# Another order for the unmasked five-batch attention items, and the row maxima split on their bits

## The edit

1. For steps whose `cur` is an unmasked attention item and whose `far` meets `early(far)`, with n > 0 (in this kernel steps 1 to 7 and 15 to 22, that is 15 of the 36 attention items), TensorE and VectorE get lists of their own. On TensorE the maxima of `nxt` are turned after the second turned pair of `cur` instead of before it; the first sums go ahead of that pair; the V products are issued as four quarters, two of them between and after the last sums, two after the second scores pair of `far`. On VectorE the two split operations open the step, the second row maximum of `far` goes ahead of the routing and the reciprocal, the third ahead of the residuals, and the fourth after `weigh`. All matmuls of these steps remain.
2. In all 36 attention items the split of the maxima takes two VectorE operations instead of four. The reduction writes its f32 result into the 128-column layout at once; the upper 16 bits of each word, read as bf16 with a stride of two, are the part; a subtraction leaves the rest. TensorE turns the same strided view.

```diff
@@ set-up and tiles
-      s_psum=4, max_read=4, m_split=3, m_parts=1, mT_psum=1, mT_ready=1, st_psum=4, exp_done=4,
+      s_psum=4, max_read=4, m_split=1, m_parts=1, mT_psum=1, mT_ready=1, st_psum=4, exp_done=4,
-        NEGM = sb("NEGM", [S, 2, 2, HH])
-        MRES = sb("MRES", [S, 2, 2, HH])
-        MPARTS = sb("MPARTS", [S, 2, 128], BF16)
+        NEGM = sb("NEGM", [S, 2, 128])
+        def neg_part(it, k):
+            return NEGM[:, it.n % 2, :].rearrange("s (a k e) -> s a k e", a=2, k=8, e=HH)[:, :, k, :]
+        def upper_half(it):
+            return NEGM[:, it.n % 2, :].bitcast(BF16)[:, 1::2]
+        def neg_upper(it, k):
+            return upper_half(it).rearrange("s (a k e) -> s a k e", a=2, k=8, e=HH)[:, :, k, :]
@@ VectorE, split_maxima and row_max
                 if k == 0:
                     wait(dve, *all_to("max_read", it.n))
-                    wait(dve, *all_to("mT_psum", it.n - 2))
-                    nc.vector.tensor_copy(part(0), negm).then_inc(sem["m_split"], 1)
-                elif k == 1:
-                    wait(dve, *at("m_split", it.n, 1))
-                    nc.vector.tensor_tensor(mres, negm, part(0), ALU.subtract).then_inc(sem["m_split"], 1)
-                elif k == 2:
-                    wait(dve, *at("m_split", it.n, 2))
-                    nc.vector.tensor_copy(part(1), mres).then_inc(sem["m_split"], 1)
+                    nc.vector.tensor_tensor(neg_part(it, 1), neg_part(it, 0), neg_upper(it, 0), ALU.subtract).then_inc(sem["m_split"], 1)
                 else:
-                    wait(dve, *at("m_split", it.n, 3))
-                    nc.vector.tensor_tensor(part(2), mres, part(1), ALU.subtract).then_inc(sem["m_parts"], 1)
+                    wait(dve, *all_to("m_split", it.n))
+                    nc.vector.tensor_tensor(neg_part(it, 2), neg_part(it, 1), neg_upper(it, 1), ALU.subtract).then_inc(sem["m_parts"], 1)
@@ row_max
-                wait(dve, *all_to("m_parts", it.n - 2))
+                wait(dve, *all_to("mT_psum", it.n - 2))
-                nc.vector.tensor_reduce(NEGM[:, it.n % 2, u % 2, u // 2:HH:2],
+                nc.vector.tensor_reduce(neg_part(it, 0)[:, u % 2, u // 2:HH:2],
@@ VectorE, a step
+                if cur and cur.att and not cur.masked and n > 0 and early(far):
+                    split_maxima(nxt, 0)
+                    split_maxima(nxt, 1)
+                    if n != RELIEVED:
+                        finish(old)
+                        moments(new, 0)
+                    spread_v(prev)
+                    if n != RELIEVED:
+                        moments(new, 1)
+                        moments(new, 2)
+                    row_max(far, 0)
+                    copy_maxima(nxt)
+                    if n != RELIEVED:
+                        normalise(new)
+                    row_max(far, 1)
+                    routes(n, True)
+                    reciprocals(cur)
+                    row_max(far, 2)
+                    if new.att:
+                        residuals(new)
+                    weigh(cur)
+                    routes(n, False)
+                    row_max(far, 3)
+                    continue
@@ TensorE
-                                    MPARTS[:, it.n % 2, :], IDENT_B[:, :]).then_inc(sem["mT_psum"], 1)
+                                    upper_half(it), IDENT_B[:, :]).then_inc(sem["mT_psum"], 1)
+            def quarter_times_v(it, r):
+                if r == 0:
+                    wait(pe, *all_to("v_ready", it.n))
+                    wait(pe, *all_to("mT_ready", it.n + 1))
+                wait(pe, *at("exp_done", it.n, r + 1))
+                for j in range(4):
+                    last = nc.tensor.matmul(M_BANK[4 * DH * j:4 * DH * (j + 1), S:2 * S], V32[:, it.slot, 4 * j + r, :],
+                                            probs(it)[:, 4 * r + j, :], start=r == 0, stop=r == 3, skip_group_check=True)
+                if r == 3:
+                    last.then_inc(sem["pv_done"], 1)
@@ TensorE, a step
+                if cur and cur.att and not cur.masked and n > 0 and early(far):
+                    if old and old.feed:
+                        wait(pe, *all_to("hid_done", old.n))
+                    if n - 1 not in GATES_BRIDGED:
+                        turned_pair(cur, 0)
+                    if n != RELIEVED:
+                        finish(old)
+                    if out_later(old):
+                        project_out(old)
+                    project_v(prev)
+                    scores_pair(far, 0)
+                    sums(cur, 0)
+                    turned_pair(cur, 2)
+                    turn_maxima(nxt)
+                    sums(cur, 1)
+                    turn_x(new)
+                    sums(cur, 2)
+                    quarter_times_v(cur, 0)
+                    sums(cur, 3)
+                    quarter_times_v(cur, 1)
+                    project(new)
+                    scores_pair(far, 2)
+                    quarter_times_v(cur, 2)
+                    quarter_times_v(cur, 3)
+                    if not out_later(cur):
+                        project_out(cur)
+                    routes(n)
+                    continue
```

More of the change, by code:

```diff
@@ L486, in _ @@
             pool.wait_ge(sem["consts_set"], 8)
-            nc.gpsimd.memset(MPARTS[:, :, :].rearrange("s p c -> s (p c)").bitcast(F32), 0.0).then_inc(sem["m_cleared"], 1)
+            nc.gpsimd.memset(NEGM[:, :, :], 0.0).then_inc(sem["m_cleared"], 1)
             for i in (0, 1):
@@ L644, in split_maxima @@
             def split_maxima(it, k):
[L646 to L650, removed]
                 if k == 0:
                     wait(dve, *all_to("max_read", it.n))
-                    wait(dve, *all_to("mT_psum", it.n - 2))
-                    nc.vector.tensor_copy(part(0), negm).then_inc(sem["m_split"], 1)
-                elif k == 1:
-                    wait(dve, *at("m_split", it.n, 1))
-                    nc.vector.tensor_tensor(mres, negm, part(0), ALU.subtract).then_inc(sem["m_split"], 1)
-                elif k == 2:
-                    wait(dve, *at("m_split", it.n, 2))
-                    nc.vector.tensor_copy(part(1), mres).then_inc(sem["m_split"], 1)
-                else:
-                    wait(dve, *at("m_split", it.n, 3))
-                    nc.vector.tensor_tensor(part(2), mres, part(1), ALU.subtract).then_inc(sem["m_parts"], 1)
+                    nc.vector.tensor_tensor(neg_part(it, 1), neg_part(it, 0), neg_upper(it, 0), ALU.subtract).then_inc(sem["m_split"], 1)
+                else:
+                    wait(dve, *all_to("m_split", it.n))
+                    nc.vector.tensor_tensor(neg_part(it, 2), neg_part(it, 1), neg_upper(it, 1), ALU.subtract).then_inc(sem["m_parts"], 1)
             def copy_maxima(it):
@@ L923, in _ @@
             row_max(a, 3)
-            for k in range(4):
+            for k in range(2):
                 split_maxima(a, k)
@@ L1043, in _ @@
                 for k in range(4 + lag):
-                    if lag and split and together and k < 4:
+                    if lag and split and together and k < 2:
                         split_maxima(split, k)
@@ L1052, in _ @@
                             moments(it, k - lag - 1)
-                    if not lag and split and together:
+                    if not lag and split and together and k < 2:
                         split_maxima(split, k)
@@ L1535, in sums @@
                     last.then_inc(sem["sums_done"], 1)
+            def quarter_times_v(it, r):
[8 more added lines that the diff above has]
+                    last.then_inc(sem["pv_done"], 1)
             def probs_times_v(it):
-                wait(pe, *all_to("v_ready", it.n))
-                wait(pe, *all_to("mT_ready", it.n + 1))
                 for r in range(4):
[L1541 to L1544, removed]
+                    quarter_times_v(it, r)
             def project_out(it):
```

## The computation

```python
def attention(x, source, wq, wk, wv, wo, scale):    # 16 heads of 8
    q, k, v = heads(norm(x) @ wq), heads(source @ wk), heads(source @ wv)
    p = softmax(q @ k.T * scale)                    # 128 x 128, or 128 x 77 for cross
    return x + merge(p @ v) @ wo
x = attention(x, norm(x), ...)                      # layers 2, 3: masked
x = attention(x, context, ...)
x = x + feed(norm(x))                               # GEGLU, MoE (8 experts, top 2), MLP, MLP
```

## Baseline

| | before |
|---|---|
| time, median of 3 (lowest to highest) | 427.27 us (426.79 to 428.57) |
| the profiled execution: time, span of its slowest core | 428.42 us, 426.6 us |
| spans of the 8 cores | 422.8 to 426.6 us |
| TensorE matmul busy | 362.4 us (85%) |
| VectorE busy | 273.3 us (64%) |
| ScalarE busy | 205.0 us (48%) |
| GpSimd busy | 83.6 us (20%) |
| mean granted TensorE clock, slowest core | 0.968 |

### Its profile

One profiled execution on the slowest core, in us unless ns is written; L12 is line 12 of the kernel. 1 busy time (PEld: TensorE's weight loads), 2 busy tenths in 40 slices (PEclk: granted clock), 3 DMA queues, 4 the chain that ended last, 5 costly groups with the idle time before them and its releaser, 6 DMA issues.

```text
span 426.6 us, 15267 instructions; the slowest of 8 cores (422.8 to 426.6 us)
## 1 busy us (share of the span) xinstructions
PE 362.4 (85%) x5954; PEld 293.3 (69%) x5954; DVE 273.3 (64%) x966; ACT 205.0 (48%) x525; POOL 83.6 (20%) x164
## 2 busy tenths in 40 slices
PE   7888898699888888889999999778878886879787
PEld 6665666588755655669999989656556765756576
DVE  6678888657768788753542533468676447885742
ACT  6325454445435554336566566534443452444354
POOL 5322222202312221100000201012121131221110
PEclk9889999989969999889999999999999999998999
DMA  4543445301434557100000101121120022221100
GB/s 103 122 110 90 104 98 139 101 2 29 91 88 120 144 128 199 57 2 2 2 0 2 38 8 32 31 49 38 41 61 18 2 53 62 46 63 46 40 4 25
DMA packets 61634, 25.49 MB, mean 60 GB/s; under 512 B 50555, under 2 KB 57212, under 8 KB 61564
## 3 DMA queue, kind: packets, MB, share of 16 engines
q1 hardware_dynamic: 60732, 24.26, 23.2%
q10 hardware_dynamic: 832, 0.26, 0.3%
HBM read 10.08 MB, written 0.26 MB: 24 GB/s over the span
## 4 chain that ended last, share of the span: by engine, by line
issue 71%; POOL 14%; PE 9%; DVE 3%; ACT 1%; DMA 1%; ACTq 0%; POOLq 0%; DVEq 0%
POOL RSTD L496 5%; POOL PARTS L507 4%; POOL XB L502 4%; PE OB L1566 2%; PE T L1552 2%; DMA X<-x 1%; PE A L1387 1%; DVE XN L625 1%; PE MB L1542 1%; POOL GATE L577 1%; PE OB L1532 1%; PE MB L1336 1%; ACT PT L1202 0%; PE A L1363 0%; PE A L1392 0%
## 5 line engine op out<-in xcount | busy, mean ns | idle before, releaser
L674 DVE TENSOR_REDUCE NEGM<-S 128x4 f32<-128x308 f32 (+1 forms) x144 | 79.7, 573 | 11.0 <-PE S L1447 6.5
L1147 ACT ACTIVATE PTC<-T 77x512 f32<-77x512 f32 x72 | 38.8, 588 | 53.9 <-PE T L1510 53.8
L496 POOL TENSOR_TENSOR RSTD<-VE,NHALF 128x1 f32<-128x1 f32 x55 | 30.1, 548 | 174.5 <-DVE VE L619 174.5
L1147 ACT ACTIVATE PT<-T 128x512 f32<-128x512 f32 x72 | 39.1, 594 | 44.4 <-PE T L1482 21.2
L681 DVE RECIPROCAL REC<-OB 128x128 f32<-128x128 f32 x36 | 34.4, 956 | 34.2 <-PE OB L1532 34.2
L507 POOL TENSOR_TENSOR PARTS<-QK,PARTS 128x256 bf16<-128x256 f32 x36 | 24.1, 669 | 153.9 <-ACT PARTS L1189 153.9
L1202 ACT ACTIVATE PT<-T,COL 128x128 f32<-128x128 f32 x112 | 32.0, 370 | 21.0 <-PE T L1552 21.0
L1566 PE MATMUL OB<-W,PT 128*128 128x128 f32 x264 | 35.7, 278 | 2.4 <-ACT PT L1202 1.7
L1552 PE MATMUL T<-XT,W 128*128 128x128 f32 x272 | 36.0, 277 | 0.0
L1566 PEld LDWEIGHTS OB<-W,PT 128*128 128x128 f32 x264 | 32.1, 192 | 3.6 <-ACT PT L1202 2.2
L1552 PEld LDWEIGHTS T<-XT,W 128*128 128x128 f32 x272 | 32.8, 192 | 0.7 <-ACT PT L1202 0.7
(11 more groups left out here) (176 smaller groups left out, 706.0 us busy)
## 6 DMA issues: line engine op xcount, KB each, us to landing
QKS<-PARTS SPq DMA_DIRECT2D x212, 64.0 KB, 2.0
W<-weights SPq DMA_DIRECT2D x31, 256.0 KB, 3.8
X<-x SPq DMA_DIRECT2D x1, 320.0 KB, 3.7
ROW<-rows SPq DMA_DIRECT2D x1, 320.0 KB, 3.2
TILE<-tiles SPq DMA_DIRECT2D x1, 320.0 KB, 2.9
QKS<-PARTS ACTq DMA_DIRECT2D x4, 64.0 KB, 2.1
ROW<-rows SPq DMA_DIRECT2D x1, 256.0 KB, 2.9
out<-X SPq DMA_DIRECT2D x4, 64.0 KB, 1.6
```

The costliest lines, as they stand in the source:

```text
L496: nc.gpsimd.tensor_tensor(RSTD[:, p:p + 1], VE[:, p:p + 1], NHALF[:, :], ALU.pow).then_inc(sem["x_rstd"], 1)
L674: nc.vector.tensor_reduce(NEGM[:, it.n % 2, u % 2, u // 2:HH:2], S_BANK[u % 2][:, 0:4 * it.keys].rearrange("p (h k) -> p h k", h=4), AX.X, ...
L1147: nc.scalar.activation(probs(it)[0:it.keys, 4 * u:4 * u + 4, :].rearrange("p h s -> p (h s)"), T_BANK[u % 2][0:it.keys, :], ACT.Exp, scale ...
```

## Expected

The prediction took TensorE as the nearest bound where the change acts, its largest gaps being waits for VectorE. It summed 427.3 - 6.3 (reordered steps) - 3.5 (shorter split elsewhere) = 417.5 us, range 411 to 424 us.

## Timing with the edit

The edit hardly moved the run time (+0.3%).

| | after |
|---|---|
| time, median of 20 (lowest to highest) | 429.75 us (427.04 to 430.47) |
| before, measured beside it, median of 20 | 427.75 us (426.79 to 430.38) |
| ratio after / before | 1.003, 95% interval 1.0018 to 1.0043 |
| the profiled execution: time, span of its slowest core | 430.33 us, 428.5 us |

What follows compares the result with a forecast made beforehand.

Steps and rivals of the forecast that it cites:

- The wait ahead of the maxima's turn, 9.3 us, would go nearly whole: TensorE, about 15 layer 1 cross-attention steps: its 0.6 us wait per step before turning maxima goes nearly whole, 9.3 us.
- The small wait for these rows: TensorE, 20 to 78 and 120 to 172 us: waiting for the normalised rows was counted as small, 1.1 us.
- 3 us given back at the weighted output: TensorE's 1.7 us wait for weighted output grows, behind a third row maximum and residuals; 3 us back, net 6.3 us.
- 3.5 us from two operations fewer outside the reordered steps: Steps whose order stays: the two-operation split takes 0.4 us off each of ten TensorE waits, 4.0 us, 3.5 us counted.
- The strongest other side: the weighted output comes late and the score banks come free late, 427 to 429 us: VectorE holds each of 15 steps 0.8 us longer, costing 12 us against 9.3 and 3.5 us saved; own chance not given.

## Review

### Why the prediction was wrong

**The main cause.** The change is two things, a split of the row maxima in two VectorE operations instead of four, and a new order. The new order by itself costs about 0.8% (1.003 / 0.9946 = 1.008), and takes back what the shorter split brings. With the split alone the kernel took 425.31 us (ratio to before 0.9946), with the whole change 429.75 us (1.003). It costs this because a GpSimd operation that nothing in the change touches, the subtraction for the low parts of q and k (0.67 us), now runs beside VectorE's first split operation. That operation lasts 0.61 us in six of the 15 reordered steps and 0.40 us in five, instead of about 0.2 us, and ends 0.03 us behind GpSimd's. X, the addition of the attention output, stands behind it on VectorE and is on the loop of a step, so a step takes 6.88 us instead of 6.52 us (steps 17 to 21; 6.63 instead of 6.18 us in steps 3 to 6). When GpSimd alone was made to wait for the split, with every list of the changed VectorE and TensorE kept, the steps took 6.56 and 6.19 us and the kernel 424.18 us (ratio 0.9919). The 15 reordered steps together took 98.33 us before, 96.91 us with the split alone, 99.89 us with the whole change and 96.55 us with it and GpSimd made to wait. So the collision costs 3.3 us there, and without it the new order is worth 0.4 us over the split alone.

That an operation is held until another engine's ends is what the Trainium skill says in "SBUF — State Buffer", section "SBUF: two separate sides": a VectorE operation with two SBUF inputs and a GpSimd one that reads SBUF contend for one port pair, the first has it for its whole duration, and the other fully blocks. The trace agrees: the split starts 0.09 us after the subtraction where it lasts 0.61 us and 0.30 us after it where it lasts 0.40 us, and both end 0.03 us after it. X, a VectorE addition with one operand in PSUM, ran beside the same subtraction in the kernel with X ahead of the split and took its usual 0.29 us.

**Why the two came to coincide.** The third row maximum stands ahead of the residuals (what the bf16 copies of q and k leave over). The residuals, and with them ScalarE's and GpSimd's parts, therefore come later in relation to the weighting: the subtraction starts 0.61 us after it instead of 0.23 us. With that one swap undone the split took 0.17 to 0.23 us again. The time (427.86 us) did not fall to that of the split alone. VectorE waits for the copied projections ahead of the residuals in the old order too (3.5 us from 120 to 172 us; 3.7 us with the swap undone), and in the new one the projections start 1.27 us behind the turn of x instead of 0.97 us. Two quarters of the V products stand ahead of them there; that these make the 0.30 us is read from the list, no run took them away. The maximum ahead of the residuals fills the wait and so pays for the quarters, and it brings the collision.

**Point by point.**

- *The wait ahead of the maxima's turn, 9.3 us, would go nearly whole.* It went, and this was the step that failed: with the 3 us given back it was to be worth 6.3 us, and it was worth next to nothing. With the split alone that wait fell from 3.8 us to none in the stretch from 120 to 172 us, yet the wait for the normalised rows rose from 0.3 to 4.6 us and a step stayed at 6.51 us. A step is a loop: weighted output, output projection, X, moments, GpSimd's root, normalised rows, turn of x, projections and scores, residuals, weighted output. The maxima are a branch that ends on a TensorE which waits for the normalised rows right behind it. The small wait for these rows that I read as 1.1 us from 20 to 78 us was small because the other one stood in front: with the split alone it was 4.3 us. The split alone took 1.4 us off the 15 steps (98.33 to 96.91 us), and the new order with the collision gone 0.4 us more.
- *3 us given back at the weighted output.* A loss of about the right size was foreseen (the collision costs 3.3 us in the 15 steps), at the wrong place. TensorE's wait for the weighted output grew only from 1.7 to 2.3 us (120 to 172 us) and to 0.5 us (20 to 78 us), and from the weighting to the output projection it takes 0.34 us before and after in steps 17 to 21. The loss is between the projection and X, 0.39 us a step there, and it comes from GpSimd, which the prediction didn't look at.
- *3.5 us from two operations fewer outside the reordered steps.* The mechanism holds in part: counted from weighting to weighting, the masked steps 32 and 34 take 7.16 and 7.73 us instead of 7.57 and 8.05 us, but step 33 takes 8.3 us both times. The term was too high: from item 24 to item 50 the kernel took 224.36 us instead of 225.41 us, 1.0 us less. It was 2.6 us less where GpSimd was made to wait; there the granted clock fell 6 times on the 8 cores together between 190 and 412 us, and 14 times in the changed kernel. TensorE's wait for the maxima from 270 us on fell from 8.1 to 3.8 us, but its waits for the normalised rows and for ScalarE's exponentials grew, from 6.2 to 7.1 us and from 3.2 to 5.7 us: most of this wait moved too.
- *The strongest other side: the weighted output comes late and the score banks come free late, 427 to 429 us.* The time is near, by luck: its terms add up to 426.5 us, and the mechanism is another. With the third maximum moved behind the weighting the kernel took 430.54 us, and X came no earlier.
- *The first sums ahead of the turned pair*, a suspect after the result, since TensorE waits 5.1 us for X there in the two stretches: with them moved back the kernel took 429.53 us.

**What stays open.** At the middle of the cores the changed kernel is not slower: its last attention item is weighted at 412.51 us, that of the kernel before at 413.08 us, that of the split alone at 408.56 us (medians over 8 cores). Averaged over the 8 cores and all executions, the span is 424.0 us with the whole change, 424.0 to 424.8 us before (in three sets of rounds), 420.6 us with the split alone and 419.5 us with the change and GpSimd made to wait. So the collision explains why the saving of the split, some 3.4 us, is lost. That the time is even 0.3% above that of the kernel before is a matter of the slowest core, and there the granted TensorE clock counts. In the changed kernel the cores line up by it:

```profile
core 2: 428.5 us, clock 0.964
core 5: 422.6 us, clock 0.980
```

The first step of unmasked items after the masked ones (item 35) took 8.54 us after and 7.60 us before (medians, from weighting to weighting), though its lists didn't change but for the split. The slowest core's stretches there, before and then after (window, length, busy of five engines, granted clock, DMA share, GB/s):

```profile
314.00:318.00 4.00, 2.96 (x81) 1.98 (x74) 2.48 (x6) 1.70 (x5) 0.66 (x1) 1.00 0.10 20
```

```profile
314.00:318.00 4.00, 3.81 (x61) 2.92 (x63) 0.91 (x2) 1.56 (x4) 0.54 (x2) 0.59 0.19 43
```

At 0.59 most of the stretch ran at the lower of the two clock levels, 1.2 GHz; before it, from 305 to 314 us, the clock was 0.99 with TensorE busy 6.75 of 9 us. After, seven of the eight cores had such a fall between 308 and 318 us; before, three had one at 315 to 320 us, two at 302 to 306 us and three none near it. In the changed kernel the seven cores with the fall took 8.52 to 9.21 us for item 35, the one without it 7.60 us. With the low parts held back two had one there (305 to 310 us), and item 35 took 7.60 us again. But with the split alone six cores had one there (305 to 314 us) and took 8.6 to 8.7 us, and the kernel was at 425.31 us all the same: so the falls do not make the difference between that kernel and the changed one. Against the kernel before they may well make the 0.3%, and keep part of the split's saving from the slowest core. Which part, and why a kernel that is at another time at that point gets one there, was not settled.

### What to carry to other kernels

A wait is worth its length only if nothing behind it on the same engine waits for the same loop; write down the loop that comes back to itself (here through X) and count only the links on it. When a list is reordered, look at what the engine that isn't reordered runs meanwhile: here a small VectorE operation with both operands in SBUF that started beside a GpSimd subtraction ended only with it, and the profile shows that as a longer busy time, not as a wait. A group whose mean rises with its shape unchanged is the sign.

### What the hardware showed that I had not expected

- A 128x16 VectorE subtraction took 0.61 us beside a 0.67 us GpSimd subtraction and 0.17 us without it, and its end lay 0.03 us behind GpSimd's. In the kernel before, a row maximum (one operand, in PSUM) that ran beside the same GpSimd operation for nearly its whole length kept its 0.47 us.
- A TensorE list that finishes its last sums 0.22 us earlier won nothing, and 5.1 us of waits at the first sums cost nothing.
- Item 35's step took 8.52 to 9.21 us on the seven cores of the changed kernel on which the granted clock fell in it, and 7.60 us on the one where it did not: at least 0.9 us, more than the shorter split saves in a step (0.3 to 0.4 us in the masked steps 32 and 34).
